# A state-space layer and its FFN: all 16 scan steps of a tile on two halves of 256 channels

## What was changed

The constant WHOLE lists the steps that `scan_step` does on 512 columns in one instruction each; the other steps are done as two instructions of 256 columns, each waiting for its own half alone. The list becomes empty, so steps 0, 1, 2, 4, 6, 7, 8, 9, 10, 13 and 14 now go in halves too, as 3, 5, 11, 12 and 15 did before. Semaphores count two for a whole step and one for each half, so the other engines' waits stay as they are.

```diff
-WHOLE = (0, 1, 2, 4, 6, 7, 8, 9, 10, 13, 14)
+WHOLE = ()
```

## What the kernel has to compute

```python
dt = softplus(dt @ dt_proj_w.T + dt_proj_b)
dA = exp(dt[..., None] * A)                       # (b, l, 512, 16)
dBu = (dt * u)[..., None] * Bm[:, :, None, :]
def step(h, inp):
    dA_t, dBu_t = inp
    h = dA_t * h + dBu_t
    return (h, h)
_, h_seq = lax.scan(step, h0, (dA, dBu))          # over l
y = einsum('lbin,bln->bli', h_seq, Cm) + u * D
```

## The kernel as it stood

| | before |
|---|---|
| median of 3 runs | 2667.74 us |
| the profiled execution: time, span | 2669.91 us, 2668.1 us |
| VectorE busy | 2200.5 us (82%) |
| TensorE matmul busy | 2073.9 us (78%) |
| ScalarE busy | 1850.4 us (69%) |
| GpSimd busy | 1752.3 us (66%) |
| mean granted TensorE clock | 0.949 |
| chain that ended last, by engine | ScalarE 27%, issue 25%, VectorE 22%, TensorE 18% |

### Profiler output for the unedited kernel

How to read it: one execution, slowest core, us unless ns; L and a number is a source line. 1 busy time by engine, 2 the same in 40 slices (tenths; PEclk the granted TensorE clock), 3 DMA queues, 4 the chain that set the end, 5 groups by cost and what they waited for, 6 DMA issues and landing times.

```text
span 2668.1 us, 47045 instructions
## 1 busy us (share of the span) xinstructions
PE 2073.9 (78%) x11396; PEld 1274.9 (48%) x11396; DVE 2200.5 (82%) x4590; ACT 1850.4 (69%) x3061; POOL 1752.3 (66%) x2822
## 2 busy tenths in 40 slices
PE   1578888878878777887878878787887878887785
PEld 1334545545545444554545544454554555554444
DVE  1288898879889798998889889888988979999983
ACT  1577776767867776876767777676776777777772
POOL 0846676667667677666767757666766767776444
PEclk9689999999989999999999999999999999999997
DMA  4331232232223133123223213223222313322210
GB/s 99 58 59 40 49 60 50 42 57 54 42 53 57 32 59 57 39 52 57 48 44 58 53 38 59 45 44 58 54 42 54 56 33 59 58 51 41 50 29 8
DMA packets 96222, 133.30 MB, mean 50 GB/s; under 512 B 16781, under 2 KB 92301, under 8 KB 92622
## 3 DMA queue, kind: packets, MB, share of 16 engines
q1 hardware_dynamic: 96078, 131.93, 25.9%
HBM read 71.59 MB, written 58.72 MB: 49 GB/s over the span
## 4 chain that ended last, share of the span: by engine, by line
ACT 27%; issue 25%; DVE 22%; PE 18%; DVEq 1%; POOL 1%; ACTq 1%; DMA 0%; POOLq 0%; SPq 0%
DVE X L703 8%; DVE ah L698 7%; ACT dA L501 5%; PE G L342 4%; ACT dA L508 4%; PE Y L334 3%; PE X L325 3%; PE E L318 3%; ACT L542 2%; ACT hid L602 2%; DVE lb L790 2%; ACT kf L553 2%; ACT u L547 2%; ACT L484 1%; ACT ll L562 1%
## 5 line engine op out<-in xcount | busy, mean ns | idle before, releaser
L501 ACT ACTIVATE dA<-E 128x1024 f32<-128x1024 f32 x512 | 522.5, 1020 | 665.7 <-PE E L318 659.9
L698 DVE TENSOR_TENSOR ah<-X,dA 128x512 f32<-128x512 f32 (+1 forms) x1344 | 725.8, 560 | 179.2 <-issue 84.0
L703 DVE SCALAR_TENSOR_TENSOR X<-X,bs,ah 128x512 f32<-128x512 f32 (+1 forms) x1344 | 810.1, 624 | 40.6 <-PE X L325 4.7
L325 PE MATMUL X<-rw,selX 96*128 96x512 bf16 x1024 | 411.1, 402 | 442.3 <-DVE ah L698 438.8
L508 ACT ACTIVATE dA<-dA 128x1024 f32<-128x1024 f32 x512 | 543.8, 1062 | 9.1
L325 PEld LDWEIGHTS X<-rw,selX 96*128 96x128 bf16 x1024 | 102.1, 100 | 837.9 <-DVE ah L698 751.0
L895 POOL TENSOR_TENSOR cu<-cv 128x512 f32<-128x512 f32 x64 | 81.3, 1271 | 528.2 <-ACT u L547 527.6
L318 PE MATMUL E<-rw,selE 96*128 96x512 bf16 x1024 | 323.4, 399 | 4.8 <-ACT dA L501 2.5
L342 PEld LDWEIGHTS G<-x1T,wf 128*128 128x128 f32 x2048 | 273.2, 194 | 41.7 <-issue 14.8
L833 POOL TENSOR_SCALAR zt<-hid,turn 128x128 f32<-128x128 f32 x512 | 194.0, 379 | 147.6 <-ACT hid L602 110.4
L334 PE MATMUL Y<-ah,cz 128*32 128x512 f32 x2048 | 285.8, 631 | 0.0
(11 more groups left out here) (142 smaller groups left out, 3635.2 us busy)
## 6 DMA issues: line engine op xcount, KB each, us to landing
row_store<-parts SPq DMA_DIRECT2D x384, 128.0 KB, 2.3
rw<-row_store SPq DMA_DIRECT2D x192, 256.0 KB, 6.4
xn<-in_x SPq DMA_DIRECT2D x256, 32.0 KB
xk<-in_x SPq DMA_DIRECT2D x256, 32.0 KB
out<-ot SPq DMA_DIRECT2D x256, 32.0 KB
wf<-in_w SPq DMA_DIRECT2D x2, 1024.0 KB
rw<-a_parts SPq DMA_DIRECT2D x6, 256.0 KB, 9.6
win<-in_w_in SPq DMA_DIRECT2D x1, 1024.0 KB
```

The source lines that it names most:

```text
L325: T.matmul(X[t % 2][:, :], selX[0:ROWS, :], rw[0:ROWS, j.slot(k, 2), strip(t), :], start=True, stop=True).then_inc(s_xb, 1)
L501: S.activation(flat(dA[:, t % ASTEPS:t % ASTEPS + 2, :]), E[:, :], ACT.Exp).then_inc(s_p1, 1)
L698: V.tensor_tensor(ah[:, t % ASTEPS, c], X[(t - 1) % 2][:, c], dA[:, t % ASTEPS, c], MUL).then_inc(s_ah, n)
L703: V.scalar_tensor_tensor(X[t % 2][:, c], X[t % 2][:, c], bs[:, j.slot(0, RING), t:t + 1], ah[:, t % ASTEPS, c], MUL, ADD).then_inc(s_h, n)
```

## Expected

VectorE was taken to set the pace only from dtn's end to step 2's product. Savings of 0.22 and 0.13 + 0.10 less losses of 0.16 and 0.05 give 0.24 us a tile, taken as 0.2: 13 us, so 2655 us, range 2640 to 2668.

## On the chip

Run time went up by 0.78%.

With all 16 steps in halves the kernel takes 2688.05 us (median, 2686.78 to 2688.78) against 2667.02 us for the kernel before: a ratio of 1.0078, 95% interval 1.0061 to 1.0096, so 21 us slower.

The account below looks back on a forecast made before the run.

Parts of the forecast that it names:

- Steps 5 to 12 gain nothing: VectorE's steps 5 to 12: ScalarE works there without a gap, so any gain only lengthens the wait at step 12.
- From the end of dtn: Stretch to step 2's product where VectorE sets the pace: halves save 0.24 us a tile, taken as 0.2, 13 us over 64.
- So what steps 13 and 14 lose should vanish in that wait as well: Steps 13 and 14: the halves' extra time, 0.16 us a step, disappears in dtn's 1.70 us wait for GpSimd's subtraction.
- The stall at the loop's back edge stays: Loop's jump back: VectorE's stall there was claimed to be unchanged by the halves.
- The strongest way to the other side: Steps 13 and 14 lose 0.16 to 0.2 us each, 0.15 us a tile net: 2677 us; slower was given 0.17.

## Review

### Why the prediction was wrong

Forecast were 2655 us, faster; measured were 2688, slower. The main cause is step 13. Its halves bring the VectorE instruction behind it, the second half of the rounding of the FFN's turns (kr, L781), 0.12 us later, and that is enough to lose a race with GpSimd, whose L846 (the last instruction of a split into bf16 parts) stands beside it: before, L781 started 0.04 us ahead of L846 and took 0.41 us; after, it starts 0.1 us behind and takes 1.35, in 43 of 64 tiles. That delays the layer norm's x1 (L751) until GpSimd's next long instruction, the subtraction L866, has begun, and x1 takes 2.0 us where it took 0.4, in 46 tiles. With step 13 alone put back whole, and the other ten in halves, the kernel took 2653.8 us, 34 us less; with step 13 alone in halves in the kernel before, 2722.4 us.

The sum of it: a tile that loses the race takes 38.18 us and one that doesn't 37.68, so 0.50 us in 46 tiles, 23 us; the halves' gain takes 13 off; and the stalls at the loop's back edge are 11 us longer. That makes 21 us, as measured.

Point by point:

- Steps 5 to 12 gain nothing, since ScalarE sets the pace there: right. The wait for TensorE in step 12 grew from 30.9 to 81.1 us, and step 12 begins 21.6 us after step 2 in both kernels.
- From the end of dtn (a 64-column instruction that GpSimd's subtraction held for 1.70 us) to the product of step 2, halves save about 0.2 us a tile, 13 us in all: right. Tiles that escape the race take 37.68 us against 37.90, and with step 13 whole the kernel was 13.7 us faster than before, within 2 us of the forecast time.
- "So what steps 13 and 14 lose should vanish in that wait as well": this step failed. The wait at dtn was read as room into which any delay of the instructions ahead of it would fit. It had room for dtn alone. Two instructions ahead of it, L781 and x1, were themselves short only because they began before GpSimd's L846 and L866, by 0.04 and 0.17 us in one tile of the trace of before. Both margins stood in the same timelines, and no term of the sum had them. The premise beside it, that GpSimd reaches the subtraction with no wait for VectorE, held only while L781 was short: GpSimd waited there for L781 in 4 tiles before and in 47 after.
- The stall at the loop's back edge stays: wrong. Its twelve instances went from 81.9 to 93.3 us. It is not the longer code: with step 13 whole and nearly the same code it was 81.5, and with step 13 alone in halves and nearly the code of before 7.6 to 8.1 us each. It is a second effect of the lost race. SyncE's row load begins 3.6 us behind the end of GpSimd's L846 in either kernel, while VectorE reaches its jump 4.9 us behind that end before and 5.8 after. During each stall one instruction transfer of 8 KB stands behind the row load's packets, which run in three rounds: behind two of them before, behind all three after. When these loads were started behind the stall, it fell to about 2.5 us in either kernel.
- The strongest way to the other side, steps 13 and 14 paying 0.16 to 0.2 us each, 2677 us: right in its direction and its place, not in its cause. With step 14 put back whole nothing came back (2694.0 us); with step 13 it was 34 us.

The Trainium skill, "Runtime: NRT & Kernel Launch", Instruction fetch mechanics, says that a taken branch to code outside the loaded window forces a transfer of it, and a stall until it has come. The traces agree: one instruction transfer starts and ends inside each of the twelve stalls of every kernel, and the stall ends 1.6 to 2.4 us behind it. Open is what fills that last stretch, and what made the kernel with step 13 alone in halves lose some 12 us more than the race and the stall account for.

### What to carry to other kernels

Where two engines block each other, the order in which they start is part of the schedule: look in the timelines for neighbours that begin within a few tenths of a microsecond of each other, and ask what a delay of that size does when it turns the order round. A long wait late in a chain hides delays only of what stands behind the last such neighbour, not of all that comes ahead of it. And "issue" time at a loop's back edge is not a constant: look in the DMA view for an instruction transfer in it and for the transfers that stand ahead of that one, and start them a little later if they can wait.

### What was not expected of the hardware

- A delay of 0.12 us ahead of one instruction of 0.41 us made it 1.35 us long and the next one 2.0 instead of 0.4, and the kernel 1.3% slower than without it (2688.05 against 2653.8).
- The jump back of a loop cost VectorE 6.6 to 7.1 us with three 256 KB row loads in flight beside it, 7.4 to 8.2 with the loads 0.8 us further along, and 2.4 to 2.6 with none; the late loads alone made the kernel before 2.0% faster. An 8 KB instruction transfer started 3.0 to 5.2 us into the jump, behind two or three rounds of the row loads' 16 KB packets, and 0.3 to 0.5 us into it with no loads.
- Two dependent instructions of 512 columns stand 0.79 and 0.89 us apart from start to start where each alone is busy 0.69 and 0.76; as halves, 0.66 and 0.79 (the rows from step 15 to step 1 in either kernel).
